# Front part of a transformer-block kernel rebuilt: running maximum, softmax in pieces with sums on TensorE, one block instead of three

## The chip, the cores and the metric

The kernel runs on one core of one Trainium2 chip. The metric is the device time of one execution in microseconds (us). The engines are TensorE (PE in the rows), VectorE (DVE), ScalarE (ACT), GpSimd (POOL) and SyncE (SP), which here only issues DMAs; each runs its own instruction list, and they meet at semaphores.

## The reference

Inputs: x of 16 x 256 x 256, one condition row per batch, a context of the same shape as x. LN is a layer norm without weights. Four blocks are added to x in turn:

```python
k = LN(x); t = tanh(k @ W + (cond @ U)[:, None, :])
s = einsum('bsd,bse->bde', ctx, t)
attn = softmax(s, axis=0)                  # over the 16 batches
x = x + einsum('bsd,bde->bse', ctx, attn)
x = x + narrow_mlp(LN(x))                  # 256 -> 64 -> 64 small MLPs of 16 -> 256
x = x + transformer_block(LN(x), cond, ctx)  # two attentions, gated feed-forward, norms scaled by cond
x = x + experts(LN(x))                     # 8 experts, 2 per token, limited capacity
```

The change is in the first block, and in what prepares the weights of the others.

## The kernel before

The 16 batches are worked on in G = 8 groups of GB = 2. A group has GT = 4 tiles of 128 rows; S = D = 256, and DK = 2 halves of 128 make up D. Before the main loop stand two blocks of instructions, each closed by a barrier of all engines.

The first block makes the score matrices `s`. Per group VectorE normalises the tiles into `hat` (GpSimd raises the variance to the power -1/2), TensorE turns them (`turn`), VectorE and ScalarE copy one half each into `nT`, TensorE multiplies by W into banks 2 and 3 and adds the bias row of each tile by a product with a row of ones (L387), ScalarE applies tanh, TensorE multiplies with context into banks 4 and 5, and ScalarE evicts the scores into `attn` (L344). The bias rows are written to DRAM once and read back, one group at a time. Beside that GpSimd cuts 24 weight tiles into a rough half and the rest (`cut`, L316 and L318); SP loads them raw and stores them cut (`load_raw`, `store_cut`).

The second block does the softmax over batches on the whole of `attn` (128 partitions x 8192): for each half of D, VectorE takes the maximum over 16 batches (L496) and subtracts it (L500), ScalarE takes the exponential (L546), VectorE sums (L505), takes the reciprocal (L508) and scales (L510). ScalarE issues 21 loads of small weights and cuts ten pieces of 1024 columns together with GpSimd (L541, L480). TensorE forms the embeddings of the norms' weights (L489), VectorE adds their biases (L518).

The main loop's block begins with group 0 alone: context is loaded and turned (L1088), the first block's output is formed (`l0_out`, L1106) and added to x, normalised, sent through the narrow layer (`narrow`, L1599) and normalised again, until `begin(0)` starts the projections of the first attention (`proj_qk`, L1172). For later groups the same steps are spread over the 32 slots of the group before. In each slot VectorE ends with the rest of the attention output (`o_lo`, L1439). Group 1 and later also carry in slots 4 and 5 the normalising of the group before (`x3_apply`, L1560).

At the end eight experts run, where TensorE waits for the saved rows of the expert before (`eo_saved`).

## Time and profile before

| | us |
|---|---|
| median of 3 runs | 2612.64 (2612.0 to 2615.92) |
| the profiled execution's own time | 2609.69 |
| its span, first to last instruction | 2608.0 |
| TensorE busy | 2398.1 (92%) |
| VectorE busy | 1803.4 (69%) |
| ScalarE busy | 1488.3 (57%) |
| GpSimd busy | 543.3 (21%) |

The span is that of one execution under the profiler; the time of that execution is 1.69 us longer. A busy share is an average over stages whose limits differ. A start time counts from the first instruction of the execution.

### The profile page before, as it was taken

How to read it: one execution, taken by the hardware profiler on the slowest of the kernel's cores; microseconds unless marked ns; L12 is line 12 of the kernel's file. 1: busy time of each engine (PE TensorE's matmuls, PEld its weight loads, DVE VectorE, ACT ScalarE, POOL GpSimd, SP SyncE). 2: the span in 40 equal slices, each digit the busy share in tenths (PEclk: the TensorE clock that was granted, in tenths of full speed). 3: DMA queues.
4: the chain of work that ended last, by engine and by line, in shares of the span. 5: the costliest groups of instructions: out<-in, count | busy, mean ns of one | idle time of the engine just before them, and what ended most of it. 6: DMA issues, size and time to landing. Idle time of an engine off the chain costs nothing. (4 is left out here: it accounts for less than half of the span.)

```text
span 2608.0 us, 50895 instructions
## 1 busy us (share of the span) xinstructions
PE 2398.1 (92%) x19621; PEld 2130.2 (82%) x19621; DVE 1803.4 (69%) x4738; ACT 1488.3 (57%) x4447; POOL 543.3 (21%) x461
## 2 busy tenths in 40 slices
PE   8726999999999999999999999999999935799997
PEld 5515889888988888898889888888988834799997
DVE  4566778777777876777777778777777767445452
ACT  1125666667666766766676666667667610344442
POOL 4542012001201120120012011101200100465653
PEclk9957999999999999999999999999999965899999
DMA  6831324422532343253225324422522420233431
GB/s 208 278 98 58 106 86 151 136 82 90 171 113 82 124 142 107 83 166 126 82 93 167 114 82 146 138 88 84 178 90 90 133 69 1 107 110 77 128 77 21
DMA packets 128428, 292.41 MB, mean 112 GB/s; under 512 B 14865, under 2 KB 69305, under 8 KB 128193
## 3 DMA queue, kind: packets, MB, share of 16 engines
q1 hardware_dynamic: 115056, 277.97, 32.6%
q0 software_dynamic: 7680, 10.49, 2.3%
q8 instruction: 154, 2.52, 0.4%
q10 hardware_dynamic: 5456, 0.76, 0.3%
q14 instruction: 82, 0.66, 0.1%
HBM read 262.95 MB, written 26.23 MB: 111 GB/s over the span
## 5 line engine op out<-in xcount | busy, mean ns | idle before, releaser
L972 ACT ACTIVATE arena<-bank,nmx 128x256 f32<-128x256 f32 x1024 | 482.1, 488 | 26.9 <-DVE nmx L1421 23.9
L978 ACT ACTIVATE arena<-bank 128x512 f32<-128x512 f32 x464 | 255.1, 596 | 282.6 <-PE bank L1202 280.9
L1172 PE MATMUL bank<-parts 128*128 128x256 f32 x3072 | 410.7, 284 | 2.5 <-DVE parts L1416 2.5
L1172 PEld LDWEIGHTS bank<-parts 128*128 128x128 f32 x3072 | 386.3, 192 | 3.9 <-DVE parts L1416 2.9
L1421 DVE TENSOR_REDUCE nmx<-bank 128x2 f32<-128x512 f32 x512 | 330.5, 680 | 28.5 <-PE bank L1193 26.4
L1430 DVE TENSOR_SCALAR arena<-arena,rrec 128x256 f32<-128x256 f32 x1024 | 322.4, 357 | 18.0
L832 POOL TENSOR_SCALAR veps<-aggr 128x2 f32<-128x2 f32 (+1 forms) x56 | 13.2, 236 | 1347.1 <-DVE aggr L1387 1124.8
L1210 PE MATMUL bank<-arena 128*64 128x256 f32 x2048 | 277.5, 392 | 8.1 <-ACT arena L983 4.7
L1202 PE MATMUL bank<-ident,arena 128*128 128x128 f32 x2048 | 280.3, 280 | 0.0
L1193 PEld LDWEIGHTS bank<-parts 64*128 64x128 f32 x3072 | 197.6, 185 | 91.9 <-issue 85.0
L1426 DVE RECIPROCAL rrec<-rsum 128x2 f32<-128x2 f32 x512 | 84.8, 166 | 256.4 <-ACT arena L972 255.4
L1193 PE MATMUL bank<-parts 64*128 64x256 f32 x3072 | 250.4, 295 | 0.0
L1202 PEld LDWEIGHTS bank<-ident,arena 128*128 128x128 f32 x2048 | 219.8, 141 | 33.9 <-issue 0.2
L1182 PE MATMUL bank<-parts 128*128 128x256 f32 x1536 | 242.2, 294 | 0.0
L2112 PE MATMUL bank<-parts 128*128 128x320 f32 x1536 | 228.4, 310 | 7.1 <-DVE ctx_nat L2169 4.7
L2112 PEld LDWEIGHTS bank<-parts 128*128 128x128 f32 x1536 | 226.6, 189 | 8.7 <-issue 8.7
L1220 PE MATMUL bank<-parts 128*128 128x256 f32 x1536 | 231.0, 286 | 0.0
L972 ACT ACTIVATION_READ_ACCUMULATOR arena<-bank,nmx 128x1 f32 x1024 | 225.2, 220 | 0.0
L1317 PE MATMUL bank<-parts 128*128 128x256 f32 x1536 | 208.4, 285 | 0.4
L1220 PEld LDWEIGHTS bank<-parts 128*128 128x128 f32 x1536 | 202.8, 191 | 3.4 <-issue 2.7
L1317 PEld LDWEIGHTS bank<-parts 128*128 128x128 f32 x1536 | 192.6, 191 | 8.0 <-issue 6.2
L1182 PEld LDWEIGHTS bank<-parts 128*128 128x128 f32 x1536 | 198.5, 190 | 0.0
(276 smaller groups left out, 3725.1 us busy)
## 6 DMA issues: line engine op xcount, KB each, us to landing
parts<-cut_tiles SPq DMA_DIRECT2D x384, 512.0 KB, 3.3
cut_tiles<-parts SPq DMA_DIRECT2D x24, 512.0 KB, 3.8
ctx_nat<-in_ctx_dram SPq DMA_DIRECT2D x16, 512.0 KB, 4.5
attn<-in_L_ffn_wd_dram SPq DMA_DIRECT2D x8, 1024.0 KB, 5.5
attn<-in_L_ffn_wg_dram SPq DMA_DIRECT2D x7, 1024.0 KB, 4.9
attn<-in_L_ffn_wu_dram SPq DMA_DIRECT2D x7, 1024.0 KB, 9.3
xg<-in_x_dram SPq DMA_DIRECT2D x12, 512.0 KB, 6.0
out_dram<-z SPq DMA_DIRECT2D x8, 512.0 KB, 5.0
```

The source lines that it names most:

```text
L972: last = act.activation(probs[N % 2][u][:, t, :], bank[u][:, t * S:(t + 1) * S], ACT.Exp, bias=nmx[:, u, t:t + 1], accum_out=rsum[:, u, t: ...
L978: act.activation(pT[u][:, :, :], bank[2 + u][:, :].rearrange("p (k q) -> p k q", k=BT), ACT.Copy).then_inc(pT_saved, 1)
L1172: last = pe.matmul(b[:, w * S:(w + 1) * S], tile[i][:, w, k, :], src[j][:, k, cols], start=(k == 0 and n == 0), stop=(k == DK - 1 and n == 2))
L1182: last = pe.matmul(bank[b][:, o:o + 2 * P], keys[a][i][:, k, at:at + P], wv_p[a][j][:, k, pairs * 2 * P:(pairs + 1) * 2 * P], start=(k == ...
L1193: last = pe.matmul(bank[u][:, t * S:(t + 1) * S], qk_p[N % 2][i][rows, t * P:(t + 1) * P], qk_p[N % 2][j][rows, S:2 * S], start=(n == 0), ...
L1202: last = pe.transpose(bank[2 + u][:, k * S + t * P:k * S + (t + 1) * P], probs[N % 2][u][:, t, k * P:(k + 1) * P], ident[:, :])
L1210: last = pe.matmul(bank[5][u * DH:(u + 1) * DH, S:2 * S], v_at[s // 2 % 2][:, k, o:o + DH], pT[u][:, k, :], start=(k == 0), stop=(k == BT ...
L1220: last = pe.matmul(bank[6 + lane_of(q)][:, t * D:(t + 1) * D], o_p[part][:, t * P:(t + 1) * P], wo_p[a][w][:, h * D:(h + 1) * D], start=(h ...
L1317: last = pe.matmul(bank[up_bank(u)][:, w * S:(w + 1) * S], tile[i][:, w, k, :], h_p[j][:, k, cols], start=(k == 0 and n == 0), stop=(k == ...
L1421: dve.tensor_reduce(nmx[:, u, :], bank[u][:, :].rearrange("p (t k) -> p t k", t=BT), AX.X, ALU.max, negate=True).then_inc(negmax_ready, 1)
L1430: last = dve.tensor_scalar(p, p, rrec[:, u, t:t + 1], None, ALU.mult)
L2112: last = pe.matmul(bank[b][:, 0:EH], gu_p[i][:, o:o + P], xT_p[j][:, k * CAP + h * EH:k * CAP + (h + 1) * EH], start=(k == 0 and m == 0), ...
```

## The change

The three blocks become one: each engine runs its front list (`front_sp`, `front_pool`, `front_act`, `front_pe`, `front_dve`) and goes on into the main loop without a barrier. The loops over groups are written out.

The first stage: x and context have two buffers each. The bias rows of all batches are cut into a rough part and the rest and come back from DRAM in one transfer as two partitions; per batch one product of the short format (fp32r) adds them to 512 columns ahead of the product with W. The layer norm uses the aggregating instruction, and GpSimd adds epsilon. ScalarE makes the rough half of a weight tile, GpSimd the rest in strips of 256 columns; 20 tiles are cut in the groups, 4 after them on ScalarE and VectorE. Four of the ten pieces are cut in the groups 1 to 4. The small loads are issued by SP, five in each of the groups 2 to 5 and the last in group 6.

The softmax: VectorE keeps a running maximum in `col`. After the last group it subtracts it from pairs of batches, ScalarE takes the exponentials of each pair, TensorE adds the 16 matrices by a product with the identity, VectorE takes the reciprocal. Only the pair of group 0 is scaled then; the other 14 halves are scaled in slots 1 to 14 of group 0. The products of the norms' embeddings stand behind the narrow layer's first product, their saving behind the narrow layer, and six pieces are cut in the gaps of group 0's way to the main loop. For the experts, five semaphores of saved rows become two.

The core of the diff (removed lines are left out here; they are the two blocks printed above):

```diff
+        SHARE = [3, 2, 3, 2, 3, 2, 3, 2]
+        cuts_of = [range(sum(SHARE[:g]), sum(SHARE[:g + 1])) for g in range(G)]
+        LATE = range(sum(SHARE), CUTS)
...
+            sp.dma_start(fac2_dram.rearrange("w b d -> b w d"), as_f32(row_parts)).then_inc(rows_moved, 16)
+            sp.wait_ge(rows_moved, 16)
+            sp.dma_start(as_f32(fac_rows), fac2_dram.rearrange("w b d -> w (b d)")).then_inc(rows_moved, 16)
...
+            for g in range(G):
+                if g + 2 <= G:
+                    sp.wait_ge(hat_ready, GT * (g + 1))
+                    if g + 2 < G:
+                        sp.dma_start(xbuf[g % 2][:, :, :], x_tiles[:, GT * (g + 2):GT * (g + 3), :]).then_inc(x_loaded[g % 2], 16)
...
+                for i in cuts_of[g]:
+                    store_cut(i)
+                if g < 2:
+                    for j in range(2 * g, 2 * g + 2):
+                        load_piece(j)
+                elif g < G - 1:
+                    for _ in range(5):
+                        next(small, None)
+                if g + 2 <= G:
+                    sp.wait_ge(s_done, GB * (g + 1))
+                    if g + 2 < G:
+                        sp.dma_start(cbuf[g % 2][:, :, :], ctx_tiles[:, GT * (g + 2):GT * (g + 3), :]).then_inc(ctx_loaded[g % 2], 16)
...
+            sp.wait_ge(hat_ready, GT * G)
+            load_piece(EARLY)
+            sp.wait_ge(tr_done, DK * G)
+            load_piece(EARLY + 1)
+            sp.wait_ge(s_done, GB * G)
+            load_piece(EARLY + 2)
+            for n, w in enumerate((n1w, n2w, n3w)):
+                sp.dma_start(normw[n], kd(w)).then_inc(normw_loaded, 16)
+            for i in LATE:
+                store_cut(i)
+            for j in range(EARLY + 3, len(pieces)):
+                sp.wait_ge(raw_lo, j - 2)
+                load_piece(j)
...
+            power(0)
+            for g in range(G):
+                if g + 1 < G:
+                    power(g + 1)
+                for i in cuts_of[g]:
+                    pool.wait_ge(cut_hi, i + 1)
+                    hi, lo = cut_parts(i)
+                    lo_of(lo, raw_tile[i % RT], hi, tile_cut)
+                if 1 <= g <= EARLY:
+                    j = g - 1
                     pool.wait_ge(raw_hi, j + 1)
...
+                    lo_of(pieces[j][2], staged[j], pieces[j][1], raw_lo)
...
+            for g in range(G):
+                for j in range(2):
+                    act.wait_ge(fac_done, 2 * g + j + 1)
+                    act.activation(th[:, 2 * j:2 * j + 2, :], bank[2 + j][:, :], ACT.Tanh).then_inc(tanh_ready, 1)
+                if g + 1 < G:
+                    turned(g + 1)
+                for i in cuts_of[g]:
+                    tile_hi(i)
+                if g >= 4:
+                    act.wait_ge(raw_lo, g - 3)
+                for b in range(GB):
+                    act.wait_ge(s_done, GB * g + b + 1)
+                    act.activation(attn[:, (GT * g + b * DK) * D:(GT * g + (b + 1) * DK) * D], bank[4 + b][:, :],
+                                   ACT.Copy).then_inc(s_saved, 1)
+                if 1 <= g <= EARLY:
+                    piece_hi(g - 1)
+            exps(0)
+            turned_ctx(act, 0, 0)
+            exps(1)
+            turned_ctx(act, 0, 1)
+            for i in LATE:
+                tile_hi(i)
+            for j in range(EARLY, EARLY + 3):
+                piece_hi(j)
+            return piece_hi
...
+            def sums(k):
+                for c in range(PAIRS):
+                    pe.wait_ge(exps_ready, PAIRS * k + c + 1)
+                    for b in range(2):
+                        last = pe.matmul(bank[2 + k][:, 0:D], ident[:, :], attn_pair(k, c)[:, b, :], start=(c == 0 and b == 0),
+                                         stop=(c == PAIRS - 1 and b == 1))
+                last.then_inc(sum_done, 1)
...
+                for b in range(GB):
+                    at = (GB * g + b) * D
+                    pe.matmul(bank[2 + b][:, :].rearrange("p (t n) -> p t n", t=BT), ones_p,
+                              fac_rows[:, at:at + D].unsqueeze(1).to_broadcast([2, BT, D]), start=True, stop=False,
+                              skip_group_check=True)
+                pe.wait_ge(hT_saved, 2 * (g + 1))
+                for t in range(GT):
+                    o = bank[2 + t // 2][:, (t % 2) * D:(t % 2 + 1) * D]
+                    for k in range(DK):
+                        last = pe.matmul(o, nT[:, k, t * P:(t + 1) * P], l0w[:, k, :], start=False,
+                                         stop=(k == DK - 1 and t % 2 == 1), skip_group_check=True)
+                    if t % 2:
+                        last.then_inc(fac_done, 1)
+                if g + 1 < G:
+                    turn(g + 1)
...
+        def scaled(dve, n):
+            c, k = divmod(n, DK)
+            dve.tensor_tensor(attn_pair(k, c), attn_pair(k, c), col_k[k].unsqueeze(1).to_broadcast([P, 2, D]),
+                              ALU.mult).then_inc(attn_scaled, 1)
...
+            def larger(b):
+                dve.wait_ge(s_saved, b + 1)
+                if b > 1:
+                    dve.wait_ge(max_ready, b - 1)
+                rows = [attn[:, i * DK * D:(i + 1) * DK * D] for i in (0, b)]
+                dve.tensor_tensor(col[:, :], rows[0] if b == 1 else col[:, :], rows[1], ALU.max).then_inc(max_ready, 1)
...
+            for g in range(G):
+                turned(g)
+                if g + 1 < G:
+                    stats_of(g + 1)
+                if g > 1:
+                    larger(GB * (g - 1))
+                if g + 1 < G:
+                    apply(g + 1)
+                if g:
+                    larger(GB * (g - 1) + 1)
+            for b in range(B - GB, B):
+                larger(b)
+            dve.wait_ge(max_ready, B - 1)
+            for k in range(DK):
+                for c in range(PAIRS):
+                    dve.tensor_tensor(attn_pair(k, c), attn_pair(k, c), col_k[k].unsqueeze(1).to_broadcast([P, 2, D]),
                                       ALU.subtract).then_inc(shifted, 1)
...
+            def reciprocal(k):
+                dve.wait_ge(sum_done, k + 1)
+                dve.reciprocal(col_k[k], bank[2 + k][:, 0:D]).then_inc(dve_own, 1)
+                dve.wait_ge(dve_own, GT * G + k + 1)
+                scaled(dve, k)
+            reciprocal(0)
+            if len(LATE):
+                dve.wait_ge(tile_cut, LATE[0])
+            for i in LATE:
+                dve.wait_ge(cut_hi, i + 1)
+                hi, lo = cut_parts(i)
+                dve.tensor_tensor(lo, raw_tile[i % RT], as_f32(hi), ALU.subtract).then_inc(tile_cut, 1)
...
+                    if g == 0 and 1 <= s < DK * PAIRS - 1:
+                        scaled(dve, s + 1)
...
+                front_dve(dve)
                 for l in two:
                     add_x1(0, l)
                 for l in two:
                     x1_stats(0, l)
                 for l in two:
                     x1_apply(0, l)
+                for j in range(EARLY, EARLY + 3):
+                    if j == EARLY:
+                        dve.wait_ge(raw_lo, EARLY)
+                    piece_lo(dve, j)
+                dve.wait_ge(setup_small, 16 * SMALL)
                 narrow(0, range(INNER))
+                embeddings_saved(dve)
                 for l in two:
...
+                        for t in (ET - 2, ET - 1):
+                            pe.wait_ge(*saved_at(e - 1, t))
```

## Rows read from the trace of the kernel before

**Rows 1.** Windows by stage: length, busy us of each engine, granted clock, DMA share, GB/s.

```profile
29.90:112.80 82.90, 81.31 (x344) 56.74 (x343) 38.73 (x91) 21.51 (x36) 52.63 (x47) 1.00 0.87 274
112.80:185.40 72.60, 12.65 (x56) 11.74 (x56) 51.12 (x22) 18.72 (x15) 28.95 (x12) 0.53 0.51 150
185.40:223.50 38.10, 12.96 (x44) 7.90 (x44) 20.48 (x47) 11.49 (x22) 11.75 (x15) 0.59 0.02 7
223.50:2222.00 1998.50, 1917.63 (x16553) 1691.43 (x16553) 1499.15 (x4224) 1275.76 (x4045) 230.53 (x261) 0.97 0.34 110
```

**Rows 2.** Timeline of the first stage: start, duration, engine, line, operation.

```profile
8.39 1.38 DVE L245 TENSOR_SCALAR hat<-xg,mean,rstd 128x256 f32<-128x256 f32 x4 [1.17 <-POOL rstd L309]
...
18.45 2.08 PE L386 MATMUL bank<-arena 128*128 128x256 f32 x4
...
29.91 0.69 DVE L421 COPY arena<-bank 128x512 f32<-128x512 f32 x1 [7.28 <-PE bank L375]
...
32.81 1.01 POOL L309 TENSOR_TENSOR rstd<-veps,minus_half 128x4 f32<-128x4 f32 x1 [6.40 <-DVE veps L239]
...
39.30 1.13 PE L386 MATMUL bank<-arena 128*128 128x256 f32 x4
...
40.98 1.10 PE L375 MATMUL bank<-ident,hat 128*128 128x128 f32 x8
...
41.92 3.62 PE L399 MATMUL bank<-arena,ctx_nat 128*128 128x256 f32 x16
...
42.19 1.27 POOL L318 TENSOR_TENSOR parts<-arena,parts 128x512 fp32r<-128x512 f32 x1
```

**Rows 3.** The copies of the transposed rows: durations in ns, first and last start.

```profile
L421 DVE COPY arena<-bank x8: 692/692/693, 13.8 to 99.2; 128x512 f32<-128x512 f32 x8
```

**Rows 4.** Timeline of the softmax over batches and beside it.

```profile
126.17 10.42 PE L489 MATMUL bank<-condT,arena 128*128 128x16 f32 x48 [13.37 <-DMA arena<-in_L_xcond_norm_w_dram]
...
144.88 7.12 ACT L546 ACTIVATE attn<-attn 128x4096 f32<-128x4096 f32 x2
...
155.82 1.75 DVE L508 RECIPROCAL arena<-arena 128x256 f32<-128x256 f32 x1
...
157.60 4.43 DVE L510 TENSOR_TENSOR attn<-attn,arena 128x4096 f32<-128x4096 f32 x1
157.65 6.60 POOL L480 TENSOR_TENSOR parts<-hat,parts 128x1024 fp32r<-128x1024 f32 x1
```

**Rows 5.** Timeline from the first output product to the main loop.

```profile
185.45 3.78 PE L1106 MATMUL bank<-attn,arena 128*128 128x256 f32 x8 [0.69 <-ACT arena L916]
...
202.90 10.57 DVE L1599 SCALAR_TENSOR_TENSOR arena<-ctx_nat,small_w,arena 128x256 f32<-128x256 f32 x15
...
223.52 2.93 PE L1172 MATMUL bank<-parts 128*128 128x256 f32 x12 [2.45 <-DVE parts L1416]
...
227.17 0.42 DVE L1445 SCALAR_TENSOR_TENSOR parts<-bank,parts 128x256 fp32r<-128x256 f32 x1 [3.71 <-ACT parts L966]
```

**Rows 6.** Timeline of ScalarE's DMA queue: the list of single words.

```profile
121.98 5.50 ACTq L528 DMA_DIRECT2D ffb_sb<-in_L_xcond_ff_b_dram  x1
```

**Rows 7.** Windows: the first stage's DMA, and the clock behind it.

```profile
40.00:100.00 60.00, 58.41 (x257) 40.73 (x257) 32.90 (x76) 16.13 (x27) 41.24 (x37) 1.00 0.93 296
117.00:118.00 1.00, 0.00 (x0) 0.00 (x0) 1.00 (x1) 0.00 (x0) 0.00 (x0) 0.73 0.89 257
```

**Rows 8.** DMA issues: stores of cut tiles, size, us to landing.

```profile
cut_tiles<-parts SPq DMA_DIRECT2D x24, 512.0 KB, 3.8
```

**Rows 9.** Timeline of VectorE: slots 4 and 5 of group 0, then of group 1.

```profile
261.90 0.43 DVE L1439 TENSOR_TENSOR parts<-bank,parts 128x256 fp32r<-128x256 f32 x1
...
267.71 0.42 DVE L1439 TENSOR_TENSOR parts<-bank,parts 128x256 fp32r<-128x256 f32 x1
...
495.00 0.72 DVE L1560 TENSOR_SCALAR ctx_nat<-z,aggr,rstd 128x256 f32<-128x256 f32 x2
...
500.65 0.73 DVE L1560 TENSOR_SCALAR ctx_nat<-z,aggr,rstd 128x256 f32<-128x256 f32 x2
```

More of the change, by code:

```diff
@@ L1070, in _ @@
                 hi_ctx(0)
+                for j in range(EARLY + 3, len(pieces)):
+                    piece_hi(j)
                 lane_hi(1, 0, 4)
@@ L1717, in _ @@
                 lane_lo(1, 0, 4)
+                for j in range(EARLY + 3, len(pieces)):
+                    piece_lo(dve, j)
                 begin(0)
```

580 lines of the change are left out of this document (250 added, 330 removed).

## The prediction

> **What bounds the kernel now.** I read the windows by stage first, because one share of busy time for the whole kernel says nothing of a front of 223 us. They show four stages [rows 1]. Up to 112.8 us the first stage forms the sixteen score matrices; from 30 us on TensorE is busy in 81.3 of 82.9 us. From 112.8 to 185.4 the softmax over batches runs, with TensorE busy in 12.7 of 72.6 us. From 185.4 to 223.5 group 0 is led through the narrow layer, one dependency after the other. Then the main loop runs, TensorE busy in 1917.6 of 1998.5 us. What the front costs is the start of the first product of the main loop.
>
> Next I read the timeline of one group in the first stage [rows 2]: a tile of the first product lasts 1.68 us (39.30 to 40.98: two products in four instructions, then the bias row's behind them), so a group of four 6.7; the transposes take 1.1, the scores 3.6. That is 11.4, and the copies of the transposed rows stand 11.55 apart from the second (29.91) to the eighth (99.2) [rows 2, 3]. TensorE sets the pace there. In the middle stage the reader should see long operations that take turns [rows 4]: two exponentials of 4096 columns take 7.12, one scaling of 4096 columns on VectorE 4.43, a reciprocal 1.75. The last stretch begins with the first output product at 185.45 and ends with the first of the main loop at 223.52, 38.1 later [rows 5].
>
> **The first stage after the change.** The four bias-row products of a group become two short ones of 512 columns. Their price is in no row; below it is 0.2 each, by one instruction of 256 columns (3.62 us for sixteen is 0.23 [rows 2]), above 0.5 each, by two such. I take 0.6 for both, between the ends. The first product is then 0.6 + 3.8 (sixteen instructions, four of which last 1.03 to 1.13 with the end of the last), the transposes 1.1, the scores 3.6, handing over 0.5: 9.6 us a group on TensorE, 1.9 less than now.
>
> But the new order makes another chain longer. I count from the end of group g+1's transposes, for the groups g = 1 to 4, which also cut a piece of weights. ScalarE now does the rough halves, between the transposed copy and the evictions: its copy takes 0.6, two or three tiles 0.6 each. TensorE ends the scores at 3.7; the second eviction (0.6, as a copy of 512 columns lasts 0.69 on VectorE [rows 2]) ends at 4.4; the rough half of a 1024-column piece takes 1.0 (3.56 for 4096 [rows 4]), until 5.5. POOL has done its two or three tiles (1.27 each) by 5.2, waits for that piece and subtracts it in twice 1.27, to 8.0. VectorE's two new maxima a group (4.43 for 4096 columns, so 0.6 each) hold POOL up: its subtraction of 1024 columns lasted 6.60 where VectorE scaled for 4.43 beside it [rows 4], instead of some 2.5. I add one maximum: 8.6. Only then does POOL come to the power of the next group (epsilon 0.3, power 1.0, to 10.0); VectorE normalises (1.4 with POOL at rest, by the row at 8.39), TensorE transposes (1.1), and with handing over the cycle closes at 12.9 [rows 2]. That is more than TensorE's 9.6. So what TensorE saves isn't reached in those four cycles.
>
> The Trainium skill says the same of that row: by "SBUF — State Buffer", section "SBUF: two separate sides", a VectorE operation with two SBUF inputs and a GpSimd operation that reads SBUF exclude each other for a whole instruction. The trace agrees, 6.60 against some 2.5. Without such a lock the sum would end 2.4 lower; with both maxima in the way of POOL, 2.4 higher.
>
> In sum: the bias rows go through DRAM as before, but the first product at the slow rate (four instructions in 2.08, against 1.13 later [rows 2]) is shorter, so group 1's transposes end at 28 instead of 29.9. Cycle 0, half of it slow, takes 10.8; four cycles 12.9 each; one without a piece 9.7; the tail (scores 3.7, first product 4.9, scores 3.8) 12.4. That ends at 112.5.
>
> The small loads move from ScalarE's DMA queue, where nobody else waited, into SP's. One of them, a list of single words, held its queue for 5.50 us [rows 6], and in group 3 it stands with four others ahead of loads of x and context; SP waits there some 7 us a cycle for cuts anyway. I take 2.5 of it, bounds 0 and 8. The scores end at 115, against 112.8 now: the stage gains nothing. Bounds: 102 if the chain through POOL doesn't show (28 + 10.8 + five times 9.6 + 12.4 = 99, but DMA, at a share of 0.93 and 296 GB/s already [rows 7], can't be driven much harder), and 123 with all of the small loads' time.
>
> **The softmax after it.** The maximum over sixteen batches moves into the groups. From the end of the scores: eviction 0.6, last maximum 0.7, first shift 0.6, first exponential 0.6, with handing over 0.3: TensorE starts its sums at 2.8. It adds sixteen matrices by the identity, thirty-two instructions at 0.23 [rows 2]: 7.4, slower than the 0.6 a pair (eight pairs, 4.8) of VectorE and of ScalarE [rows 4], so it sets the pace: 10.2. Transposing context and copying it, 1.3: 11.5. ScalarE waits for that before the second half's exponentials: 0.6 and 7.4 more, 19.5. Transpose and copy again: 20.8. Then come the four late tiles, which VectorE does before the second reciprocal: rough half and rest of the first, 1.3; its store must land (3.8 [rows 8]) before the fourth's slot is free: 26.0; fourth tile 1.3; reciprocal 1.75 [rows 4]; first pair scaled 0.6: 29.8. The first output product can start 29.8 after the scores, against 72.6 [rows 1]: 42.8 less. The weights' pieces, the norms' weights, context and x come earlier or beside it; the barriers at both ends of the stage lie inside the 72.6.
>
> TensorE's clock decides the sums. The granted clock fell to half within 117 to 118, some 4.7 us after the last product [rows 7]. The 2.8 us of rest here are shorter, so I count full speed; at half the sums cost 14.8 more.
>
> **From the first output product on.** The 38.1 us [rows 5] keep their links. Three pieces' rests (3 x 1.1 by 4.43/4) fall where VectorE waits for the narrow layer's first result; the products of the norms' embeddings, 10.42 us in the middle stage [rows 4], beside VectorE's 10.57 us of the narrow layer [rows 5]; their saving, twelve short operations, while TensorE makes the output of that layer. The last three pieces' rests, 3.3, fall in the 3.71 us for which VectorE waits for the first rounded keys [rows 5]. If one of these covers is short, 1 to 2 us show. The second output product now begins in a stretch that starts behind 9 idle us: at the slow rate (3.78 for eight instructions [rows 5]) it costs up to 1.9 more. I take 1.0 for all, bounds 0 and 5.
>
> In group 0's slots 1 to 14 VectorE scales one more pair each, 0.6. Group 1 carries two extra normalisings (0.72 together) in its fourth and fifth slots, and there the slot lasts 5.65 (495.00 to 500.65) where group 0's lasts 5.81 [rows 9]: such work is covered by TensorE. Cost 0; without the cover 14 x 0.6 = 8.4. Of the experts' five waits for saved rows two remain, on the same last saves: 0, as the last tile still ends last.
>
> Sum: first stage +2.2, softmax −42.8, last stretch +1.0: −39.6. The profiled execution took 2609.69, so 2570.1; the median of the runs shown is 2612.64, 3 us more, which the range takes in. A measurement of this kernel tells some 0.2%, 5 us, from no change.
>
> **Rivals.** *The first stage speeds up* to TensorE's 9.6 us in every group. For it: POOL has less work per tile, since the rough half leaves it. Against it: the order of POOL's queue, with the piece ahead of the power. Scores at 102: 2557. Chance 0.17.
>
> *The front is paced by something slower*: SP behind the small loads (8 instead of 2.5: 2576), scaling uncovered (8.4: 2578), or the sums at half clock (14.8: 2585). For it the row of 5.50 us; against it that the clock held for over 4 us of rest. Chance 0.21. The skill's "DMA: Bandwidth & Descriptors", section "Queues, rings and completion order", gives each issuing engine rings of its own that are consumed in order, so that small loads would also delay the data behind them; no run here shows it yet.
>
> *Slower than before*: POOL blocked by VectorE. If every subtraction of the first stage is stretched as at 157.65, 2.6-fold, the 5.7 us a cycle become 15, and with them four cycles lose 37, the fifth and the first the rest: 2610 and over. It decides once POOL loses 8 us in each of five cycles. Against it: VectorE has 1.2 us of such work a group. Chance 0.03. *That the change does nothing measurable* would need the softmax's chain to be paid elsewhere in full: 0.02.
>
> **How the numbers follow.** The forecast, 2570, has 0.57, with 2562 to 2578 as its own range. The range, 2556 to 2587, takes in the faster first stage and each single loss; it leaves out two losses together and the slow end. Faster 0.95, same 0.02, slower 0.03.
>
> **What the profile would show.** Right: transposed copies 12 to 13 us apart for four groups, the scores ending at 112 to 118, the first output product some 30 later, and 38 to 40 us from it to the main loop's first. Wrong: copies 10 us apart; loads of x in group 3 issued late by SP; the sums' instructions at 0.45 us; slots 1 to 14 of group 0 longer than 5.9 where they were 5.8; POOL's subtractions of 256 columns over 1 us each.

## The result and the profile after

The changed kernel took 2569.69 us, the median of four runs (2565.1 to 2572.95), beside 2614.28 of the kernel before on the same chip: a ratio of 0.983, 95% interval 0.9811 to 0.9849. The forecast was 2570.0 in a range of 2556 to 2587. The profiled execution took 2565.1 (span 2563.1), 44.6 us less than that of before, where the sum of the prediction was 39.6 less.

The windows by stage of the kernel after stand against [rows 1]: from the copy for group 1 to the end of the scores, the softmax, the stretch from the first output product, the main loop over the same 1998.5 us.

```profile
24.70:112.60 87.90, 71.74 (x302) 56.79 (x301) 33.68 (x93) 35.56 (x61) 48.30 (x67) 0.90 0.85 266
112.60:140.50 27.90, 15.22 (x72) 12.99 (x72) 17.91 (x25) 15.78 (x26) 0.93 (x2) 0.90 0.71 262
140.50:178.90 38.40, 23.02 (x92) 18.20 (x92) 25.64 (x63) 14.75 (x25) 11.87 (x11) 0.59 0.24 83
178.90:2177.40 1998.50, 1916.59 (x16553) 1690.23 (x16553) 1510.20 (x4242) 1275.95 (x4045) 233.85 (x265) 0.97 0.34 110
```

The scores end where they did (112.6 against 112.8), the softmax takes 27.9 instead of 72.6, the last stretch 38.4 instead of 38.1, and the main loop has the same load on TensorE (1916.6 against 1917.6 us). The whole gain is in the second line. In the first, TensorE now rests for 16 of 88 us and its mean clock is 0.90: less work, but not less time.

The timeline of the first stage shows why. A cycle is the time from one copy of the transposed rows to the next. First the second cycle, then one of the next three, then the wait for x of the last group; the copies of the transposed rows (L569) start at 13.74, 24.73, 33.99, 50.04, 63.30, 77.47, 90.73 and 101.36 [rows 3].

```profile
34.87 0.65 SPq L342 DMA_DIRECT2D z<-in_x_dram  x1
...
39.94 2.77 POOL L395 TENSOR_TENSOR parts<-attn,parts 128x256 fp32r<-128x256 f32 x4 [1.99 <-ACT parts L424]
42.96 1.40 DVE L555 BATCH_NORM_STATS2 stats<-z 128x6 f32<-128x256 f32 x4 [8.28 <-DMA z<-in_x_dram]
...
44.86 0.58 POOL L388 TENSOR_SCALAR veps<-aggr 128x4 f32<-128x4 f32 x1 [2.15 <-DVE aggr L558]
...
48.03 1.97 PE L478 MATMUL bank<-ident,hat 128*128 128x128 f32 x8 [6.32 <-DVE hat L564]
...
56.56 2.78 POOL L395 TENSOR_TENSOR parts<-attn,parts 128x256 fp32r<-128x256 f32 x4 [1.19 <-ACT parts L424]
...
59.62 1.04 POOL L390 TENSOR_TENSOR rstd<-veps,minus_half 128x4 f32<-128x4 f32 x1
60.69 1.38 DVE L564 TENSOR_SCALAR hat<-xg,aggr,rstd 128x256 f32<-128x256 f32 x4 [4.78 <-POOL rstd L390]
62.12 1.14 PE L478 MATMUL bank<-ident,hat 128*128 128x128 f32 x8 [2.92 <-DVE hat L564]
63.06 5.30 PE L515 MATMUL bank<-arena,xg 128*128 128x256 f32 x16
...
95.15 1.41 DVE L555 BATCH_NORM_STATS2 stats<-z 128x6 f32<-128x256 f32 x4 [3.73 <-DMA z<-in_x_dram]
```

At 56.56 to 63.06 stands the forecast chain: POOL's piece of weights, behind it the power, then normalising, transposes, scores. In the cycle before, x came last: asked for at 34.87, it landed at 42.96, just when POOL's piece was done (39.94 and 2.77), and POOL then idled 2.15 us until VectorE had the statistics of it (44.86). And the scores at 63.06 last 5.30 instead of 3.62 [rows 2], with a lower granted clock behind TensorE's rest; windows of that clock:

```profile
45.00:50.00 5.00, 1.97 (x9) 1.97 (x10) 2.33 (x6) 0.00 (x0) 1.48 (x2) 0.60 1.09 353
60.00:65.00 5.00, 2.88 (x13) 2.52 (x14) 2.67 (x6) 1.63 (x3) 1.16 (x2) 0.80 0.64 138
```

The timeline of the softmax shows the forecast order, against [rows 4]:

```profile
114.11 9.72 DVE L604 TENSOR_TENSOR attn<-attn,col 128x512 f32<-128x512 f32 x16
...
115.52 7.17 PE L485 MATMUL bank<-attn,ident 128*128 128x256 f32 x32 [2.99 <-ACT attn L429]
...
124.34 7.17 PE L485 MATMUL bank<-attn,ident 128*128 128x256 f32 x32 [1.20 <-ACT attn L429]
...
133.92 4.42 SPq L325 DMA_DIRECT2D cut_tiles<-parts  x4
136.64 0.63 ACT L420 ACTIVATE parts<-arena 128x512 fp32r<-128x512 f32 x1 [2.50 <-DMA cut_tiles<-parts]
...
137.91 1.75 DVE L609 RECIPROCAL col<-bank 128x256 f32<-128x256 f32 x1
...
140.53 3.75 PE L1160 MATMUL bank<-attn,arena 128*128 128x256 f32 x8 [8.59 <-DVE attn L536]
```

In the last stretch the second output product was quick, and POOL's addition was slow beside VectorE's three subtractions (one is shown), as the timeline says:

```profile
145.13 1.99 PE L1160 MATMUL bank<-attn,arena 128*128 128x256 f32 x8 [0.85 <-DVE xg L1625]
...
151.70 1.22 DVE L541 TENSOR_TENSOR parts<-z,parts 128x1024 fp32r<-128x1024 f32 x1
151.86 5.53 POOL L907 TENSOR_TENSOR xg<-xg,bias_bc 128x1024 f32<-128x1024 f32 x1 [0.85 <-DVE ctx_nat L1448]
```

### The profile page after: what moved, and what is told of

The parts are those of the page before. It is cut to its first block and busy times, and to the rows that moved or that the text cites. A ratio compares the mean times of both kernels' runs of the same rounds, so it can differ in the third digit from the quotient of the medians.

```text
span 2563.1 us, 50866 instructions
## 1 busy us (share of the span) xinstructions
PE 2393.7 (93%) x19637; PEld 2138.4 (83%) x19637; DVE 1776.8 (69%) x4773; ACT 1502.9 (59%) x4485; POOL 507.7 (20%) x467
```

## The experiments

All are edits of the kernel after. The table gives for each its ratio to the kernel before (where it was executed several times), and from its profile: when the copy of the last score matrix begins, how long from there to the first output product, from that to the first product of the main loop, and from there to the end of the span.

```
edit                        ratio (95%)             scores  to output  to main  rest
none (kernel after)         0.983  (0.9811-0.9849)  112.57   27.96     38.38   2384.2
1  piece behind power       0.9834 (0.9805-0.9863)  118.26   29.66     40.57   2388.7
2  x asked for early        0.9816 (0.9787-0.9846)  107.65   27.94     38.39   2384.3
3  both                     0.9779 (0.975-0.9808)   102.3    31.0      40.63   2387.1
4  reciprocal first         0.9812 (0.978-0.9844)   113.78   23.29     40.91   2390.4
5  no scaling in slots      0.9828 (0.9812-0.9845)  113.04   29.65     40.60   2385.9
6  maximum at once          one run, 2578.69        111.93   42.57     38.06   2384.1
7  sums on VectorE          one run, 2574.12        112.88   35.09     40.62   2383.5
8  small loads on ScalarE   one run, 2568.61        116.23   27.96     38.38   2384.3
9  3, piece behind norm     0.9796 (0.9773-0.982)   101.09   29.66     38.37   2384.1
10 small loads late         0.9846 (0.9825-0.9867)  111.24   31.93     38.63   2388.0
11 9, new ScalarE order     0.9751 (0.9732-0.9771)  101.2    22.6      39.92   2386.5
12 11, small loads in gap   0.9762 (0.9739-0.9785)   94.06   21.63     44.96   2390.9
```

(In 3 and 11 the last two copies share one row; their second start is the row's end less 0.60.) "To main" falls into two sizes, 38.1 to 38.6 and 40.6, also where the edit can't touch it (11 lies between, 4 and 12 have causes of their own); more on that under experiment 5. "To output" has two sizes as well, 27.95 and 29.65, where the softmax is the same (none, 2 and 8; 1, 5 and 9): there the first sums lasted 7.17 or 8.86, behind the same rest of TensorE of 3.0 us. The rest varies by some 7 us, so effects of a few us are read from the front's marks, each in one execution. Where the first stage is the same (none, 4, 5 and 7), the scores end within 1.2 us of one another.

**1. POOL's piece behind the power.**

```
                 if g + 1 < G:
                     power(g + 1)
+                if 2 <= g <= EARLY + 1:
+                    j = g - 2
+                    ... (wait for raw_hi, lo_of: as below)
                 for i in cuts_of[g]:
                     ...
-                if 1 <= g <= EARLY:
-                    j = g - 1
-                    pool.wait_ge(raw_hi, j + 1)
-                    lo_of(pieces[j][2], staged[j], pieces[j][1], raw_lo)
```

> The rest of a piece of weights is subtracted by POOL one group later, behind the power of the next group, where its rough half has long been made; nothing is left out. In the kernel after, the copies of the transposed rows stand 16.05, 13.26, 14.17 and 13.26 us apart from the second to the sixth group. Theory A, POOL's queue (power behind the wait for the piece) sets the pace of these cycles: the power no longer waits for evictions and piece, some 3 us of the chain and the idle time of TensorE go, and with them part of the slow clock in the scores (5.1 to 5.3 us instead of 3.6); the cycles fall to 10 to 11 us, the scores end at 101 to 106 instead of 112.5, the time falls by 6 to 11 us. Theory B, the transfers set the pace (the x of the group after next lands late, as at 42.96, and DMA is nearly full): the wait moves from the power to the loads, the copies stay 12.5 to 14 apart, the scores end at 110 to 113, the time falls by 0 to 2 us.

Neither. The scores ended 5.7 us later, at 118.26. The cycles were 9.27, 18.36, 11.36, 17.07, 11.33 and 12.36: the two that had no other wait came down to 11.3, near theory A's 10 to 11, and the other two grew, as did the last. The timeline of the first long one:

```profile
44.55 1.41 DVE L555 BATCH_NORM_STATS2 stats<-z 128x6 f32<-128x256 f32 x4 [8.98 <-DMA z<-in_x_dram]
...
48.12 2.91 POOL L395 TENSOR_TENSOR parts<-attn,parts 128x256 fp32r<-128x256 f32 x4
48.19 3.00 DVE L564 TENSOR_SCALAR hat<-z,aggr,rstd 128x256 f32<-128x256 f32 x4 [1.25 <-POOL rstd L390]
...
51.24 1.97 PE L478 MATMUL bank<-ident,hat 128*128 128x128 f32 x8 [8.63 <-DVE hat L564]
```

Two things are to be seen. VectorE waits 8.98 us for x: as soon as POOL's wait is gone, the loads are last. And the piece, now beside the normalising, stretches it from 1.38 to 3.00. POOL's 2.91 is hardly longer than its usual 2.78, so it is VectorE that waits. Four normalisings lasted 3.00 like this, 6.5 us more in all; how much of the loss is theirs and how much the loads' wasn't taken apart.

**2. x asked for early.**

```
+            def load_x(n):
+                sp.wait_ge(hat_ready, GT * (n - 1))
+                ... (the load of group n's x, as below)
             for g in range(G):
-                if g + 2 <= G:
-                    sp.wait_ge(hat_ready, GT * (g + 1))
-                    ... (load of x, group g + 2)
+                if g == 0:
+                    load_x(2)
+                if g + 3 <= G:
+                    load_x(g + 3)
```

> SP issues the load of x for group g+3 at the head of group g, as soon as its buffer is free, ahead of the group's stores of cut tiles and its load of context; nothing is left out. Theory A (POOL's queue paces): only the two cycles shorten in which VectorE's statistics waited for x, the one of 16.05 us (x asked for at 34.87, landed 42.96) by 2 to 3 us and the last by up to 2; the others stay at 13 to 14; scores end at 108 to 110. Theory B (transfers pace): all cycles shorten, to 11 or less, and the scores end below 106. A third result, no change at all, would say that DMA was full and the order of the asking doesn't matter.

As theory A has it, and a little more: cycles of 9.26, 12.42, 13.31, 13.08, 13.24 and 9.57. The second lost 3.6 us and the last 1.1; of the three paced by POOL two stayed and one lost 1.1. With a start 0.8 later the scores ended at 107.65, 4.9 earlier.

**3. Both.**

> Both edits at once: POOL's piece behind the power, and x asked for early; nothing is left out. Theory A: the cycles come near to TensorE's own 9.6 us plus what the clock takes, 10 to 10.5 us; scores end at 98 to 103, the time is 10 to 14 us below that of the kernel after. Theory B: the bytes bound the stage (a share of DMA of 0.93 at 296 GB/s before, and already shorter now); then the scores can't end much before 106 to 108, whatever the order, and both edits together give little more than the better one.

The scores ended at 102.3, 10.3 earlier, where the one edit alone lost 5.7 and the other alone won 4.9: each edit alone leaves the other's wait standing, and only both together free the cycle. The cycles were 9.27, 9.57, 11.54, 10.15, 13.47 and 10.21. Of the 10.3 some 5 were given back later in this execution: the sums began at the slow rate (9.65 instead of 7.17), and the last stretch was one of the long ones. In the first stage normalising was still stretched. The timeline of both:

```profile
51.00 2.91 POOL L400 TENSOR_TENSOR parts<-attn,parts 128x256 fp32r<-128x256 f32 x4
51.06 3.00 DVE L569 TENSOR_SCALAR hat<-xg,aggr,rstd 128x256 f32<-128x256 f32 x4 [1.94 <-POOL rstd L395]
...
105.86 9.65 PE L490 MATMUL bank<-attn,ident 128*128 128x256 f32 x32 [4.17 <-ACT attn L434]
```

**4. The second reciprocal ahead of the late tiles.**

```
             reciprocal(0)
+            reciprocal(1)
             if len(LATE):
             ...
-            reciprocal(1)
```

> VectorE makes the second reciprocal, and scales the first pair, ahead of the rests of the four late tiles; nothing is left out. Theory A, the prediction's working, in which the wait for a landing store of a late tile stands in front of the second reciprocal: the first output product starts 6 us earlier (from 28.0 after the scores' end to 22 or 22.5), and the time falls by 5 to 6 us, unless the late tiles are then needed. Rival: the first output product isn't what the narrow layer waits for, since the weights' pieces on ScalarE and VectorE (whose rests stand in VectorE's queue behind the late tiles) come no earlier; then the first product of the main loop moves by 2 us or less.

The first output product came 4.7 us earlier behind the scores (23.29), and 6.4 earlier than in the executions whose first sums lasted 8.86 as here (29.65), which is theory A's 6. But 2.5 were given back at once. The timeline:

```profile
137.56 4.42 SPq L325 DMA_DIRECT2D cut_tiles<-parts  x4
140.94 0.69 DVE L620 TENSOR_TENSOR parts<-arena,parts 128x512 fp32r<-128x512 f32 x1 [2.21 <-ACT parts L420]
141.55 0.68 DVE L1625 TENSOR_TENSOR xg<-xg,bank 128x512 f32<-128x512 f32 x1
...
142.29 3.44 PE L1160 MATMUL bank<-attn,arena 128*128 128x256 f32 x8 [2.79 <-DVE xg L1625]
```

The product was done at 139.5, and the addition that reads it (L1625) stood behind the last late tile, whose rough half waited for a landing store. So that wait was moved, not removed, and it costs 1.9 (TensorE idles 2.79 instead of 0.85 between the two output products). The second product is also slower, 3.44 instead of 1.99, and the first quicker, 2.43 instead of 3.75.

**5. No scaling in slots 1 to 14.**

```
-                    if g == 0 and 1 <= s < DK * PAIRS - 1:
-                        scaled(dve, s + 1)
...
-                        pe.wait_ge(attn_scaled, DK * (g + 1))
+                        pe.wait_ge(attn_scaled, DK)
```

> The fourteen scalings of pairs of score matrices in group 0's slots 1 to 14 are left out (that part of the output product uses exponentials that aren't divided by their sums); the first two scalings stay. Theory A, the prediction's: TensorE covers them in the main loop, so the time from the first product of the main loop to the end (2384.2 us) changes by less than 1 us. Rival: VectorE carries the slots of group 0, and 14 x 0.6 = 8 us go.

Theory A: 2385.9 us from the main loop's first product to the end, against 2384.2 with the scalings; nothing was gained. This run also shows the other size of the softmax, 29.65, and of the last stretch, 40.60. In its timeline the first sums last 8.86 and not 7.17, the second output product 3.78 and not 1.99, and beside POOL's addition it is VectorE that is held up:

```profile
115.99 8.86 PE L485 MATMUL bank<-attn,ident 128*128 128x256 f32 x32 [2.98 <-ACT attn L429]
...
147.29 3.78 PE L1160 MATMUL bank<-attn,arena 128*128 128x256 f32 x8 [0.85 <-DVE xg L1623]
...
155.80 3.26 POOL L907 TENSOR_TENSOR xg<-xg,bias_bc 128x1024 f32<-128x1024 f32 x1 [0.85 <-DVE ctx_nat L1448]
...
156.77 3.37 DVE L541 TENSOR_TENSOR parts<-hat,parts 128x1024 fp32r<-128x1024 f32 x1
```

The granted clock was 0.50 in this run from 118 to 120 us and from 146 to 150 us, and 1.00 in the kernel after from 117.5 to 119.5 and from 146 to 150. Up to there the two kernels have the same instructions. It falls out one way or the other from run to run, and not always both times the same: experiment 9 has slow sums and a quick second product.

**6. The maximum at once.**

```
-                if g > 1:
-                    larger(GB * (g - 1))
...
+            dve.wait_ge(s_saved, B)
+            for k in range(DK):
+                dve.tensor_reduce(col_k[k], by_dtile[:, k].rearrange("p b e -> p e b"), AX.X,
+                                  ALU.max).then_inc(max_ready, 1)
```

> The running maximum is undone alone: no maximum within the groups, and two reductions over the sixteen batches, 7.0 us each in the kernel before, behind the last scores; nothing is left out. Theory A: the first output product comes 13 us later after the scores' end, 41 us instead of 28, less than 14 only because the last pair's maximum of 0.9 falls away; and TensorE, idle for 16 us ahead of its sums, does the first of them at the slow clock (0.45 instead of 0.22 us each), which costs up to 3.5 more. VectorE's maxima don't hold up POOL much, so the first stage shortens by 2 us at most. Rival: the two maxima of a group block POOL (a VectorE operation with two inputs beside a GpSimd operation), and without them the cycles shorten by 1.5 us each, so that the net loss is 6 or less.

Theory A: the first output product came 42.57 behind the scores, 14.6 later. Without the maxima the scores ended 0.6 earlier, so these hardly held up POOL. The timeline shows both costs, the reductions and the slow start of the sums (8.75 instead of 7.17):

```profile
112.56 13.92 DVE L597 TENSOR_REDUCE col<-attn 128x256 f32<-128x4096 f32 x2 [11.15 <-ACT attn L444]
...
127.92 8.75 PE L485 MATMUL bank<-attn,ident 128*128 128x256 f32 x32 [16.02 <-ACT attn L429]
```

**7. The sums on VectorE.**

```
-                dve.wait_ge(sum_done, k + 1)
-                dve.reciprocal(col_k[k], bank[2 + k][:, 0:D]).then_inc(dve_own, 1)
+                dve.wait_ge(exps_ready, PAIRS * (k + 1))
+                dve.tensor_reduce(col_k[k], by_dtile[:, k].rearrange("p b e -> p e b"), AX.X, ALU.add).then_inc(dve_own, 1)
+                ...
+                dve.reciprocal(col_k[k], col_k[k]).then_inc(dve_own, 1)
```

> The sums on TensorE are undone alone: VectorE reduces the sixteen exponentials of each half (some 7 us a half, as for the maximum before), then the reciprocal; nothing is left out. Theory A: the sum over a half can't start before its last exponential, while TensorE's runs along with them. First half's exponentials end at about 120, the second's, which wait no more for the transposes behind the sums, at 126; VectorE's reductions then stand at 120 to 127 and, with a reciprocal of 1.75 and a scaling of 0.7 between, 129.5 to 136.5. The late tiles come between them, as now. The first output product starts at 139 to 144 instead of 140.5: a loss of 0 to 4 us, so that the sums on TensorE by themselves would be worth little beside the running maximum and the split into pairs. Rival: the sums on TensorE carry the gain of this stage (two reductions of 7 us less, 10 us or more lost without them).

Between the two: 7.1 us lost. The first reduction ran from 124.06, as soon as VectorE had shifted, and the second was held up behind the late tiles:

```profile
124.06 7.06 DVE L607 TENSOR_REDUCE col<-attn 128x256 f32<-128x4096 f32 x1
...
137.64 0.69 DVE L619 TENSOR_TENSOR parts<-arena,parts 128x512 fp32r<-128x512 f32 x1 [2.21 <-ACT parts L420]
138.25 7.06 DVE L607 TENSOR_REDUCE col<-attn 128x256 f32<-128x4096 f32 x1
```

Theory A let the first reduction begin at 120, but VectorE was shifting until 124. So of the 44.7 us of the softmax the maximum is 14.6 and the sums 7.1. The other 23 (pairs instead of halves, barriers, work moved out) weren't taken apart by runs, and each of the two was undone with the other in place, so they need not add up. The timeline of the kernel before shows the largest part of them:

```profile
141.08 1.06 ACT L541 ACTIVATE parts<-xg 128x1024 fp32r<-128x1024 f32 x1 [27.64 <-issue]
...
148.51 7.27 DVE L505 TENSOR_REDUCE arena<-attn 128x256 f32<-128x4096 f32 x1 [10.71 <-ACT attn L546]
```

ScalarE issued its small loads from 115.15 to 141.03 (nearly all of the 27.64 in the row), then cut four pieces, and only at 144.88 began the exponentials; VectorE had shifted both halves by 137.80 and waited 10.71 us. Behind that stood two scalings of whole halves (4.43 and 4.52) where now two of 0.69 are left, and from the saved embeddings (177.16) to the first output product another 8.3 us. No run tests what each of these is worth by itself.

**8. The small loads on ScalarE's queue.**

```
             for g in range(G): ...
-                elif g < G - 1:
-                    for _ in range(5):
-                        next(small, None)
...
+            for _ in small_loads(act):
+                pass
             turned(0)
```

> The small loads go back from SP to ScalarE's queue, at its beginning; nothing is left out. Theory A: on SP they cost nothing that shows (its five in group 3 took 5.3 us in all, the list of single words only 0.5, in a time in which SP waits for cuts anyway), so the scores' end moves by less than 1 us. Rival, the prediction's: they hold up loads of x and context by 2.5 us, and the scores end that much earlier without them. The list of single words should hold its queue for some 5 us on ScalarE again, if it is the queue that makes the price; 0.5 if it is what stood around it.

ScalarE issued until 21 us, and so the second copy came at 30.57, 5.8 later. From there to the last scores it took 85.66 us, where the kernel after took 87.84 (24.73 to 112.57). The list of single words held ScalarE's queue for 1.29 (L267), so the queue alone doesn't make its price. The timeline of that queue:

```profile
5.79 1.29 ACTq L267 DMA_DIRECT2D ffb_sb<-in_L_xcond_ff_b_dram  x1
```

**10. The small loads late.** They follow the norms' weights in SP's program:

```
                 sp.dma_start(normw[n], kd(w)).then_inc(normw_loaded, 16)
+            for _ in small_loads(sp):
+                pass
```

> All small loads leave the groups and are issued by SP behind the norms' weights, some 15 us of issues at about 120 to 135 us; nothing is left out. Theory A, they cost nothing in the first stage (POOL's piece ended at 73.22, when x had landed at 69.3): the scores end within 1 us of 112.6, and the front loses 1 to 3 us afterwards, since the stores of the late tiles (133.9) wait for SP. Rival, the prediction's term: 2.5 us of the first stage are theirs, and the scores end at 110 or earlier; in the run with the loads at ScalarE's beginning the cycles were 2.2 shorter in sum, behind a start that was 5.8 later.

The scores ended at 111.24, between the two expectations, but with a start 0.8 later. From second copy to scores it took 85.74. Four runs with the same first stage (after, and 4, 5, 7) took 87.84 to 88.82, mean 88.55. That is 2.8 more, and 2.9 against experiment 8. But part of it lies ahead of the fourth copy (50.04 in the kernel after), where no small load has been issued yet (the first at 58.61). From the fourth copy to the scores' end the four runs took 61.88 to 62.53, mean 62.14, this one 60.13 and experiment 8 60.49: two runs that put the small loads at 2.0 and 1.7. The last cycle shows most of the 2.0: there x was asked for at 87.14, had landed at 92.80, and the cycle took 8.64; in the kernel after it was asked for at 89.70, VectorE waited for it until 95.15, and the cycle took 10.63. The timeline of VectorE, and of SP later:

```profile
92.80 1.41 DVE L552 BATCH_NORM_STATS2 stats<-z 128x6 f32<-128x256 f32 x4 [0.73 <-DMA z<-in_x_dram]
...
136.41 4.57 SPq L325 DMA_DIRECT2D cut_tiles<-parts  x4
```

Afterwards the stores of the late tiles waited for SP (136.41, not 133.92), and the front as a whole lost 2.9 us.

**9. The piece behind the normalising**, with both edits of 3:

```
                     j = g - 2
+                    pool.wait_ge(hat_ready, GT * min(g + 2, G))
                     pool.wait_ge(raw_hi, j + 1)
```

> The two edits together (piece one group later, x asked for early), and POOL begins the piece only when VectorE has normalised the group; nothing is left out. With the two edits alone the cycles were 9.57, 11.54, 10.15, 13.47 and 10.21 us, and VectorE's normalising of four tiles lasted 3.00 us beside POOL's piece of 2.9 where it lasts 1.38 by itself. Theory A, the two operations stretch each other: normalising lasts 1.38 again in all groups, the piece falls beside transposes and scores, the cycles become 9.6 to 10.5, and the scores end at 97 to 100 instead of 101.84. Rival: POOL's own work (two or three tiles, a piece, a power: up to 8.5 us) and the stores and loads behind it now set the pace, the wait is only moved, and the scores end at 101 or later.

The mechanism is theory A's, the size the rival's. Normalising lasts 1.38 again beside nothing, and the first of the cycles fell to 8.63; but the later ones were 11.32, 9.88, 11.93 and 13.24, and the scores ended at 101.09. A third wait stands behind the two, for transfers of another kind: ScalarE's rough halves wait until stores of cut tiles have landed, 14.9 us in ten waits between 34 and 101 us, with none in the kernel after; POOL's tiles wait for the rough halves, and the power stands behind the tiles. Two rows of the timeline:

```profile
51.04 1.38 DVE L570 TENSOR_SCALAR hat<-xg,aggr,rstd 128x256 f32<-128x256 f32 x4 [1.94 <-POOL rstd L395]
...
79.14 0.63 ACT L426 ACTIVATE parts<-arena 128x512 fp32r<-128x512 f32 x1 [2.70 <-DMA cut_tiles<-parts]
```

The windows of that run fit this: DMA at a share of 0.98 and 311 GB/s over the stage (0.86 and 267 in the kernel after).

```profile
34.00:101.00 67.00, 58.93 (x261) 47.15 (x259) 29.28 (x79) 31.06 (x52) 44.59 (x60) 0.95 0.98 311
```

**11. All, and a new order on ScalarE.**

```
             exps(0)
-            turned_ctx(act, 0, 0)
             exps(1)
-            turned_ctx(act, 0, 1)
+            turned_ctx(act, 0, 0)
             for i in LATE:
                 tile_hi(i)
+            turned_ctx(act, 0, 1)
```

> As the run with POOL's piece behind the normalising and x asked for early; besides, ScalarE makes the second half's exponentials ahead of the copy of the turned context, and the rough halves of the late tiles ahead of the second such copy; nothing is left out. Theory A: the scores end at 97 to 100; TensorE's second sums start right behind the first turn of context (1.2 us earlier), the late tiles fall beside them, and the first output product needs only reciprocal and scaling behind the second sums: 20.5 to 22 us after the scores' end instead of 28.0 (up to 2.5 more if the sums start at the slow clock). With 38.4 to 40.6 from there, the first product of the main loop stands at 156 to 162 instead of 178.9, and the time is 2543 to 2553. Rival: the second output product and the transposes behind it then run at the slow clock and the loads of weight pieces come no earlier, so half of the 7 us of the softmax is given back: 2553 to 2558.

2546.73 us, median of five, ratio 0.9751 (0.9732 to 0.9771): faster than the kernel after. The medians lie 23.0 us apart, the two profiled executions 13.1. The scores ended at 101.2, a little late; the first output product came 22.6 behind them although the sums began slow, and the main loop at 163.74, some 15 us earlier than in the kernel after. The timeline of TensorE:

```profile
104.58 8.59 PE L491 MATMUL bank<-attn,ident 128*128 128x256 f32 x32 [3.42 <-ACT attn L435]
...
123.82 3.05 PE L1166 MATMUL bank<-attn,arena 128*128 128x256 f32 x8 [2.87 <-DVE attn L542]
```

**12. The small loads in SP's gap**, behind the late tiles' stores:

```
             for i in LATE:
                 store_cut(i)
+            for _ in small_loads(sp):
+                pass
```

> As the run with all four edits, and the small loads leave the groups of the first stage for the gap in SP's queue behind the late tiles' stores (121.6 to 137.3 us in that run); nothing is left out. In the run before, DMA's share from 34 to 101 us was 0.97 at 307 GB/s, but only 0.88 at 251 GB/s from 65 to 80, where SP issues small loads between the large ones. Theory A, transfers pace the first stage now and the small loads hold up the asking: the scores end 2 to 3 us earlier, at 98 to 99, as in the two runs in which they left the groups, and the time falls by 1 to 3 us to about 2545. Rival: the bytes alone count; the scores end at 100 to 101.5 as before, and the time stays within 1 us, or the last weight pieces, asked for 2 us later, cost that.

The scores ended at 94.06, 7 us earlier and more than theory A gave; DMA moved 338 GB/s from 34 to 101 us instead of 307, and ScalarE's waits for stores of cut tiles fell from 17.1 us to 5.5. But the time is 2551.6 (0.9739 to 0.9785), not to be told from experiment 11. POOL's program waits for all small loads (L969 of the kernel after) ahead of the first power of the last stretch, and this power now waited for the last of them. The timeline of both:

```profile
128.05 0.59 SPq L276 DMA_DIRECT2D win_sb<-in_L_ffn_Win_dram  x1
130.25 0.23 POOL L899 TENSOR_SCALAR veps<-aggr 128x2 f32<-128x2 f32 x1 [35.23 <-DMA win_sb<-in_L_ffn_Win_dram]
```

VectorE idled for 8.22 us there, the stretch took 44.96, and the main loop began only 3.1 earlier; the rest was 4.5 longer, which stays unexplained. A version in which POOL waits later wasn't tried.

## Why the prediction was right, step by step

The mechanism and the place of the gain were right; that the forecast met the median to 0.3 us is luck. The sum started from a profiled execution of 2609.69, and the median of the kernel before is 4.6 higher, which nearly makes up for the 5.0 us by which the gain was too small (39.6 for 44.6).

**The softmax** was the step that carried it: −42.8 forecast, −44.7 measured (27.96 from the scores' end to the first output product, against 29.8). The chain is the forecast one, with the sums at full clock (7.17, forecast 7.4) and with the late tile's store in front of the second reciprocal. That store let the tile go some 1.1 sooner than the 3.8 of [rows 8] that I took. The full clock was luck: from [rows 7] I had argued that a rest of 2.8 us is too short to lose it, but behind a rest of 3.0 us the first sums lasted 7.17 here and in experiments 2, 8 and 10, and 8.67 to 8.86 in 1, 4, 5, 9 and 12. The price is 1.7 and not the 14.8 of the rival, since only the beginning of the first sums is slow (in experiment 5 the granted clock is 0.50 from 118 to 120 us and 0.93 from 120 to 122). Experiments 6 and 7 put 14.6 and 7.1 us on the two named parts. The largest item of the rest I hadn't seen: the small loads left a queue "where nobody else waited", says the prediction, but ScalarE's exponentials stood behind their issuing and four pieces, and VectorE waited 10.71 us for these. The gain of it was counted all the same, inside the 72.6.

**The first stage** was right in its sign of nothing gained (−0.2 for +2.2) and in its mechanism for three cycles; its terms were off both ways, and that they nearly cancel is luck. Group 1's copy came at 24.73 instead of 28, since the first product of group 0 soon ran faster than the slow rate that I had counted, and cycle 0 took 9.26 instead of 10.8. The four cycles with a piece took 56.7 instead of 51.6. I had counted the scores at 3.7 in them, but a TensorE that waits for POOL or x rests, its granted clock falls to its lower level (1.2 GHz; the mean in 45 to 50 us is 0.60 of full speed, in 60 to 65 us 0.80), and the scores take 5.1 to 5.3. In the first of the four not POOL but the load of x was last; the prediction had no term for it. The next wait behind POOL's was named nowhere, and experiments 1 to 3 show that it takes over where POOL's goes. The bound of 123 holds 2.5 twice (112.5 and 8 are 120.5). The bound of 102 rested on a DMA that can't be driven much harder than 296 GB/s; experiment 12 drove it at 338, and its scores ended at 94.

**The small loads**: 2.5 forecast, with bounds of 0 and 8; 1.7 and 2.0 by experiments 8 and 10, in the latter most of it through the x of the last group. The row from which I had taken the price was beside the point: the list of single words took 0.51 on SP, not 5.50, and the delay comes from all five loads of a group. The rule of the Trainium skill that I set beside it ("DMA: Bandwidth & Descriptors", "Queues, rings and completion order": an issuing engine's rings are consumed in order) isn't tested by this. In the kernel after, x behind small loads was asked for 2.6 us later than in experiment 10 and landed 2.3 later, but that is SP's own issuing: from being asked for to landing it took 5.5 us behind them and 5.7 without.

**The last stretch and the main loop**: +1.0 forecast, +0.3 in this execution. The runs take +0.3 or +2.5, by the clock of the second output product, so 1.0 lay between two values and not at one. The covers held: twelve savings of the embeddings and the pieces' rests didn't lengthen the stretch. The scaling in the slots cost nothing (experiment 5).

**The lock between VectorE and POOL** was weighed for POOL's subtractions beside VectorE's maxima, at 0.6 a cycle; they rarely met, and experiment 6 finds 0.6 in the whole stage. Where it counted, I hadn't looked: in the experiments POOL's piece beside the normalising (1 and 3 against 9: 3.00 and 1.38), and in the change POOL's addition beside the pieces' rests in the last stretch.

The rival of a faster first stage needed edits that the change doesn't have (scores at 101 to 102 with two or three of them in experiments 3, 9 and 11, and at 94 in 12). The slow rivals didn't show: POOL's subtraction of four strips stayed at 2.8 to 3.2, far from 2.6-fold.

## What to carry to other kernels

Before a chain is shortened, list the next two waits behind the one that goes: here one edit alone, on POOL's queue, lost 5.7 us, the other alone, on the loads of x, won 4.9, both together won 10.3, and then the stores of cut tiles were next. A rest that a new wait gives TensorE is paid twice, as the wait and in the clock of what follows it. A load is late because of what stands ahead of it in its queue, and a wait for all small loads reaches whoever stands behind that wait: both are to be followed in the engines' programs before anything is moved. And issuing loads took an engine's own time: in the kernel before, ScalarE's exponentials came behind 25.9 us of it.

## What the runs showed of the hardware

POOL's subtraction with two tensors from SBUF stretched VectorE's normalising of four tiles from 1.38 to 3.00 us (experiments 1 and 3), though this operation reads only one tensor; with the piece moved behind it (experiment 9) it lasted 1.38 again. The Trainium skill has it so: by "VectorE: DVE Perf Modes", section "Mode 2×_2P — use both read ports for one tensor", an fp32 operation of a tensor with scalars can use both read ports, and by "SBUF — State Buffer", "SBUF: two separate sides", such an operation and a GpSimd operation exclude each other. Another pair, in the last stretch, fell out in either way: POOL's addition 5.53 beside VectorE's subtractions of 1.22, or 3.26 with one of them at 3.37.

The same load of single words held its queue for 5.50 us in the kernel before [rows 6], on SP 0.51 in the kernel after, 1.37, 2.01 and 0.84 in experiments 1, 10 and 12, and on ScalarE's queue 1.29 in experiment 8. What made the difference wasn't settled.

With the same instructions ahead of it, the second output product lasted 1.99 or 3.78 us (kernel after and experiment 5), with the granted clock at 1.00 or 0.50, and the first sums behind a rest of 3.0 us lasted 7.17 or 8.86: two matters of some 2 us that no edit explains.
